# Token scatters spread over the following batch, and a later place for the second half of the result scatters, in a fused decoder layer

## The chip, the cores and the metric

One core of a Trainium2 chip. The metric is the device time of one launch in microseconds (us). In the text PE is TensorE, DVE is VectorE, ACT is ScalarE, POOL is GpSimd and SP is SyncE, which here only issues DMAs.

## What is computed

A decoder layer over 8 batches of 256 tokens with 128 features, in float32:

```python
x = x + attn(layernorm(x))              # rmsnorm, 16 heads of 64, causal softmax, sigmoid gates, Wout
x = x + retention(layernorm(x), ctx)    # 16 heads of 8, causal decay, K and V are the context
x = x + ffn(layernorm(x))               # 12 experts, top 3 of 12, hidden 512, gelu
# ffn: logits = x @ Wg; top-3, softmax over the three; y_e = gelu(x @ Wup[e] + bup[e]) @ Wdown[e] + bdown[e]
#      the result is the sum of the three y_e with their weights
```

## The kernel before, in words

**Attention and retention.** The outer loop runs over the 8 batches, and in a batch over 8 steps `s`, one for a pair of heads. Every engine has a program of its own, ordered by hand; semaphores tie them together, and each engine works its program strictly in order. On PE a step is `scores(s)` (L763: two mask matmuls, then eight for the logits), `qk_of(s+1)` (L743), `turn(s-1)` (L783: six transposes of probabilities, then two of `rg`, the gate over the softmax sum) and `weigh(s-2)` (L800). The mask for the second head of `scores(s)` waits until ACT has read the second head of step s-1 (`a_PA`, L772); ACT's `probs(s)` (L599) waits for DVE's `maxima(s)` (L1102). So logits, maxima, exponentials and the next logits form a ring, and PE's other work of a step lies inside it.

The work is pipelined over batches: while batch `cur` is in attention, the batch before, `prev`, is in retention. DVE forms its normalised rows `xn2` in step 3 (`first_residual`, L1148). POOL turns them into queries (`queries`, L478, three kinds of multiplication ending in `qt`), PE forms the state sums into bank `xb` (`state`, L861: two halves in step 4, two in step 5), DVE multiplies each half by the queries (`read_state`, L1160, tile `prod`) and POOL sums the products (`retained`, L465, lines 472 to 476). `deviation` (L1143) is a chain of 12 tiny DVE instructions for an inverse square root; each waits for the one before. The one into `brs` stands at the end of step 4, ahead of `ratio(4)` (L1112), which makes `rg`; its value is first read in `second_residual` in step 6 (L1176).

In steps 0 and 1 of the batch after that (`older`), DVE routes the tokens (`choose`, `route_b`, `route_c`) and POOL copies them to `packed` (`pack`, L488), forms the outer products of the next context (`outer`, L451, two multiplications of 128x1024, L463) and then scatters the tokens, with weight and result row, to the table of their experts in device memory (`dispatch`, L497): six indirect DMAs of 128 rows, which `pace` spreads by waits. `carry` (L484) is a one-column multiplication that takes the waits. Only then come the queries of the next batch.

In the last batch POOL makes its keys before the queries of batch 6, and its outer products (`kv_last`, L540) between the two halves of `retained`; DVE lays the early plan of the expert tiles in three parts after steps 2, 3 and 4 (`early_plan`, L1346).

**Experts.** 35 tiles of 256 rows, each with one expert; `EARLY` = 7 tiles are full after six batches and are started before the last two batches are scattered. For a tile n SP loads `wup`, `wdn` and the rows `xg` (`load`, L341) into one of `DEPTH` = 6 buffers, in that order, all three on one semaphore; a buffer is free once the tile six places before has its results (`f_y`, L345). PE turns the rows (`turn_tokens`), multiplies (`up`, `down`); ACT applies gelu; DVE splits operands and copies the result rows (`tokens`, L1376), then adds the bias and multiplies by the weight, read from `xg` (`results`, L1387). In DVE's program `tokens(n+1)` precedes `results(n-1)`. POOL scatters each tile's results in two indirect DMAs of 128 rows (L557 to L566), all of them after the last token scatter. A row copy waits until both scatters of the tile six places before have landed (L1384).

At the end SP reads the results back, DVE adds them, and SP stores the output.

Of the kernel before, what the change touches and what calls it, by code (L numbers as in the profile page):

```python
# [11 lines left out]
ALU = mybir.AluOpType  # L12
# [3 lines left out]
P = 128  # L16
B, S, D = 8, 256, 128
T = S // P
# [60 lines left out]
def decoder(nc, x, ctx, norm_w, wq, wkv, wout, wg, f_wg, f_wup, f_bup, f_wdown, f_bdown, tables, out):  # L79
    with ExitStack() as stack:  # L80
# [128 lines left out]
        row_i = sb("row_i", [P, DEPTH, HALVES], I32)  # L209
        bdn_sb = sb("bdn_sb", [P, E, D])  # L210
# [50 lines left out]
        ld_e = [sem(f"ld_e{u}") for u in range(DEPTH)]  # L261
        scattered = [sem(f"scattered{u}") for u in range(DEPTH)]
# [17 lines left out]
        pe_CNT, v_hit, v_filled, v_slot, v_pad, v_first, v_plan, v_fin = (sem(n) for n in ("pe_CNT", "v_hit", "v_filled", "v_slot", "v_pad", "v_first", "v_plan", "v_fin"))  # L280
        f_T, f_hi, f_w, f_xg, f_up, f_gelu, f_dn, f_y, f_out = (
# [38 lines left out]
        def _(sp):  # L320
# [20 lines left out]
            def load(n, table, k):  # L341
                u = n % DEPTH
                if n >= DEPTH:

                    sp.wait_ge(f_y, n - DEPTH + 1)  # L345
                r = sp.value_load(table[0:1, 0, k:k + 1], min_val=0, max_val=E * CAP)
                e = sp.value_load(table[0:1, 1, k:k + 1], min_val=0, max_val=E - 1)
                sp.dma_start(wup_sb[:, u, :], f_wup[bass.ds(e, 1)].rearrange("a p n -> p (a n)")).then_inc(ld_e[u], 16)
                sp.dma_start(wdn_sb[:, u, :, :], dn_v[bass.ds(e, 1)].rearrange("a p c d -> p (a c) d")).then_inc(ld_e[u], 16)
                if n == 0:  # L350

                    sp.wait_ge(dispatched, (1 + (B - 2) * T * TOPK) * 16)
                if n == EARLY:

                    sp.wait_ge(dispatched, (1 + B * T * TOPK) * 16)
                sp.dma_start(xg[:, u, :, :], xs[bass.ds(r, SLOTS), :].rearrange("(a p) w -> p a w", p=P)).then_inc(ld_e[u], 16)

# [34 lines left out]
        def _(pool):  # L392
# [104 lines left out]
            def dispatch(b, pace=None):  # L497
                if b == B - 1:
                    pool.wait_ge(padded, E * 16)
                pool.wait_ge(v_slot, at(b, 1, 1))  # L500
                pool.wait_ge(p_pack, at(b, 1, 1))
                carry(1)
                for n in range(T * TOPK):
                    if pace is not None and n:
                        pace(n)
                        carry(3 + n)
                    t, k = divmod(n, TOPK)
                    pool.indirect_dma_start(  # L508
                        out=xs, out_offset=bass.IndirectOffsetOnAxis(ap=slot_i[:, t, k:k + 1], axis=0),
                        in_=packed[:, t, k, :], in_offset=None).then_inc(dispatched, 16)  # L510
# [6 lines left out]

            outer(0)
            with pool.Fori(0, B - 2) as i:
                queries((i, 0))  # L520
                for t in range(T):
                    retained((i, 0), t)
                keep((i, 0))
                pack((i, 0))
                outer((i, 1))

                def pace(n):
                    cur = (i, 2)
                    if n in (1, 4):
                        pool.wait_ge(v_nm, at(cur, PAIRS, 3 + n // 4))  # L530
                    if n in (2, 5):
                        pool.wait_ge(a_P, at(cur, PAIRS, 3 + n // 4))
                    if n == 3:
                        pool.wait_ge(v_norm, at(cur, PAIRS, 1))

                dispatch((i, 0), pace)
            keys(B - 1, B - 2, 4)
            queries(B - 2, 8)
            retained(B - 2, 0)
            for t in range(T):  # L540
                products(t, kv_last).then_inc(p_kv, 1)
            retained(B - 2, 1)
            keep(B - 2)
            pack(B - 2)

            def pace_last(n):
                if n == 2:
                    queries(B - 1)
                    retained(B - 1, 0)
                if n == 5:  # L550
                    keep(B - 1)

            dispatch(B - 2, pace_last)
            pack(B - 1)
            dispatch(B - 1)

            for n in range(TILES):  # L557
                u = n % DEPTH
                pool.wait_ge(p_cell, n + 1)
                pool.wait_ge(f_y, n + 1)  # L560
                carry(3).then_inc(p_cell, 1)
                for a in range(HALVES):
                    pool.indirect_dma_start(  # L563
                        out=ys, out_offset=bass.IndirectOffsetOnAxis(ap=row_i[:, u, a:a + 1], axis=0),
                        in_=y_sb[:, u, a, :], in_offset=None,
                        bounds_check=TOPK * N - 1, oob_is_err=False).then_inc(scattered[u], 16)  # L566


        @block.scalar
        def _(act):  # L570
# [126 lines left out]
            def up_high(n):  # L697
                u = n % DEPTH
                act.wait_ge(ld_e[u], (n // DEPTH + 1) * 48)
                act.activation(wup_hi[:, n % 2, :], wup_sb[:, u, :], ACT.Copy).then_inc(f_w, 1)  # L700
# [26 lines left out]
        def _(pe):  # L727
# [183 lines left out]
            def step(cur, prev, nxt, older, s):  # L911
# [22 lines left out]
                if (w := lagged(cur, prev, s, 2)) and (cur is not None or s < 2):  # L934
                    weigh(*w)
                if s == 3 and nxt is not None:
                    pe.wait_ge(a_qk, at(cur, PAIRS, s + 2))
                    x_T(nxt)
                if cur is not None:
                    if s == 1:  # L940
                        values(cur, prev)
# [23 lines left out]
            def turn_tokens(n):  # L965
                u = n % DEPTH
                pe.wait_ge(ld_e[u], (n // DEPTH + 1) * 48)
                wait(pe, f_xg, n)
                for a in range(HALVES):
                    ins = pe.transpose(ffn_T[:, a * P:(a + 1) * P], xg[:, u, a, 0:D], ident[:, :])  # L970
                ins.then_inc(f_T, 1)
# [13 lines left out]
            def down(n):  # L985
# [4 lines left out]
                if n == 2:  # L990
                    pe.wait_ge(v_ret, B * 4)
                for a in range(HALVES):
                    for k in range(HC):
                        ins = pe.matmul(ffn_out(n)[:, a * D:(a + 1) * D], hT[:, n % 2, k, a * P:(a + 1) * P],  # L994
                                        wdn_sb[:, u, k, :], start=(k == 0), stop=(k == HC - 1))
# [34 lines left out]
        def _(dve):  # L1030
# [208 lines left out]
            def step(cur, prev, nxt, older, s, link):  # L1239
                if (w := lagged(cur, prev, s, 1)) and (s != 2 if cur is not None else s < 1):  # L1240
                    ratio(*w, link)
# [30 lines left out]
                if prev is not None:  # L1272
                    if s in (4, 5):
                        read_state(prev, s - 4, 1)
                    if s == 4:
                        deviation(link, brs)
# [99 lines left out]
            def tokens(n):  # L1376
# [8 lines left out]
                dve.tensor_copy(row_i[:, u, :], xg[:, u, :, D].bitcast(I32))  # L1385

            def results(n):  # L1387
# [8 lines left out]
                for a in range(HALVES):  # L1396
                    ins = dve.tensor_scalar(y_sb[:, u, a, :], y_sb[:, u, a, :], xg[:, u, a, D + 1:D + 2], None, ALU.mult)
# [84 lines left out]
```

## Time and profile before

| | |
|---|---|
| three runs | 536.22, 539.34, 539.9 us; median 539.34 us |
| the profiled execution | 538.27 us, of which 536.5 us lie between its first and last instruction |
| PE, DVE, ACT, POOL busy | 89%, 74%, 64%, 52% of the span |
| mean granted clock of PE | 0.975 of 2.4 GHz |

The span has four parts: the start and batch 0 (to about 65 us), six periods of the loop over batches (to 330 us), the last batch with the head of the experts (to about 430 us), and the experts' tiles at an even pace with the final sums. "Idle before, and who ended it" stands in square brackets at the end of a timeline row. Line numbers are those of the kernel before.

### The profile page before, as it was taken

How to read it: one execution, taken by the hardware profiler on the slowest of the kernel's cores; microseconds unless marked ns; L12 is line 12 of the kernel's file. 1: busy time of each engine (PE TensorE's matmuls, PEld its weight loads, DVE VectorE, ACT ScalarE, POOL GpSimd, SP SyncE). 2: the span in 40 equal slices, each digit the busy share in tenths (PEclk: the TensorE clock that was granted, in tenths of full speed). 3: DMA queues.
4: the chain of work that ended last, by engine and by line, in shares of the span. 5: the costliest groups of instructions: out<-in, count | busy, mean ns of one | idle time of the engine just before them, and what ended most of it. 6: DMA issues, size and time to landing. Idle time of an engine off the chain costs nothing.

```text
span 536.5 us, 12676 instructions
## 1 busy us (share of the span) xinstructions
PE 474.9 (89%) x3683; PEld 391.8 (73%) x3683; DVE 397.3 (74%) x1324; ACT 340.7 (64%) x1012; POOL 279.9 (52%) x432
## 2 busy tenths in 40 slices
PE   2889999998999999899899999858895799999991
PEld 1767786886786677678587677636675799999990
DVE  4665477887887887898788888877799465555557
ACT  3558865865875776586587577426445577777760
POOL 3400014286288258438618726852464876666664
PEclk9989999999999999999999999978998999999996
DMA  8200000000000001000000000007654887787776
GB/s 273 93 2 1 1 1 2 1 25 15 0 15 25 0 0 40 0 0 30 10 0 15 25 0 11 30 1 197 170 169 101 224 250 220 210 231 214 225 208 164
DMA packets 58196, 42.87 MB, mean 80 GB/s; under 512 B 5059, under 2 KB 51447, under 8 KB 58160
## 3 DMA queue, kind: packets, MB, share of 16 engines
q1 hardware_dynamic: 53904, 35.42, 24.0%
q0 software_dynamic: 3824, 6.49, 3.6%
q10 hardware_dynamic: 432, 0.53, 0.4%
q8 instruction: 16, 0.26, 0.2%
q14 instruction: 20, 0.16, 0.1%
HBM read 31.70 MB, written 12.16 MB: 82 GB/s over the span
## 4 chain that ended last, share of the span: by engine, by line
PE 47%; DVE 24%; issue 10%; POOL 10%; ACT 5%; DMA 2%; SPq 1%; DVEq 1%; POOLq 0%; ACTq 0%
PE zb L740 6%; PE sc L779 5%; PE ob L994 5%; PE zb L994 5%; POOL tokens_by_expert L508 4%; PE ob L808 4%; PE sc L740 4%; PE tb_a L740 3%; DVE nmx L1106 3%; PE xb L882 3%; DVE prod L1169 2%; PE xb L857 2%; PE tb_b L740 2%; POOL spare_p L486 2%; PE tb_a L792 2%
## 5 line engine op out<-in xcount | busy, mean ns | idle before, releaser
L597 ACT ACTIVATE qk<-zb 128x512 f32<-128x512 f32 x64 | 38.3, 598 | 78.0 <-PE zb L740 78.0
L563 POOL DMA_INDIRECT results_by_token<-y_sb,row_i x70 | 69.7, 996 | 25.7 <-issue 24.7
L486 POOL TENSOR_TENSOR spare_p<-tri 128x1 f32<-128x1 f32 x94 | 25.2, 269 | 103.2 <-DVE xn L1187 66.9
L604 ACT ACTIVATE p_sb<-sc,nmx 128x128 f32<-128x128 f32 x128 | 47.1, 368 | 30.3 <-DVE nmx L1106 29.6
L779 PE MATMUL sc<-qk 64*128 64x256 f32 (+1 forms) x512 | 61.5, 360 | 0.2 <-ACT qk L597 0.2
L606 ACT ACTIVATE p_sb<-sc,nmx 128x256 f32<-128x256 f32 x128 | 61.1, 477 | 0.0
L508 POOL DMA_INDIRECT tokens_by_expert<-packed,slot_i x48 | 53.5, 1114 | 8.5 <-issue 6.9
L779 PEld LDWEIGHTS sc<-qk 64*128 64x128 f32 x512 | 45.7, 193 | 16.0 <-issue 10.4
L808 PE MATMUL ob<-pT,v_sb 128*64 128x256 f32 (+1 forms) x512 | 56.1, 340 | 0.9 <-DVE oT L1124 0.9
L808 PEld LDWEIGHTS ob<-pT,v_sb 128*64 128x64 f32 x512 | 31.2, 136 | 19.7 <-issue 8.6
L1106 DVE TENSOR_REDUCE nmx<-sc 128x2 f32<-128x512 f32 x64 | 43.5, 680 | 0.0
L1124 DVE TENSOR_TENSOR oT<-ob,pT 128x256 f32<-128x256 f32 x64 | 26.9, 420 | 22.2 <-PE ob L808 22.2
L472 POOL TENSOR_TENSOR sum<-prod 128x256 f32<-128x256 f32 x30 | 21.9, 729 | 39.4 <-DVE prod L1169 39.4
L1119 DVE TENSOR_TENSOR rg<-rr,gate 128x256 f32<-128x256 f32 x64 | 39.4, 615 | 2.2
L613 ACT ACTIVATE pT<-tb_b 128x512 f32<-128x512 f32 x64 | 39.8, 622 | 0.0
L613 ACT ACTIVATE pT<-tb_a 128x512 f32<-128x512 f32 x64 | 39.2, 612 | 0.4 <-PE tb_b L797 0.4
L740 PE MATMUL zb<-xT_hi,wqk_hi 128*128 128x256 f32 x112 | 37.3, 333 | 1.4 <-ACT xN_hi L585 1.4
L994 PE MATMUL zb<-wdn_sb,hT 128*128 128x128 f32 x288 | 36.4, 281 | 0.1
L1169 DVE TENSOR_TENSOR prod<-xb,qt 128x512 f32<-128x512 f32 x30 | 20.7, 689 | 19.9 <-PE xb L882 11.2
L693 ACT ACTIVATE hT<-sc,bup_sb 128x256 f32<-128x256 f32 x72 | 28.4, 475 | 10.9 <-PE sc L740 10.9
L994 PEld LDWEIGHTS zb<-wdn_sb,hT 128*128 128x128 f32 x288 | 35.1, 198 | 0.3 <-ACT hT L693 0.3
L439 POOL TENSOR_TENSOR kq<-xn,tab 128x256 f32<-128x256 f32 x8 | 6.0, 744 | 54.9 <-DVE xn L1140 54.7
(272 smaller groups left out, 1457.7 us busy)
## 6 DMA issues: line engine op xcount, KB each, us to landing
wup_sb<-in_L_ffn_Wup SPq DMA_DIRECT2D x35, 256.0 KB, 2.8
wdn_sb<-in_L_ffn_Wdown SPq DMA_DIRECT2D x35, 256.0 KB, 3.4
xg<-tokens_by_expert SPq DMA_DIRECT2D x35, 130.0 KB, 3.3
tokens_by_expert<-padding SPq DMA_DIRECT2D x12, 260.0 KB
results_by_token<-y_sb,row_i POOLq DMA_INDIRECT x70
wkv_sb<-in_L_attn_Wkv SPq DMA_DIRECT2D x2, 512.0 KB, 6.3
ctx_b<-in_ctx SPq DMA_DIRECT2D x8, 128.0 KB, 2.1
out<-x_all SPq DMA_DIRECT2D x4, 256.0 KB, 2.3
```

Of the source, the lines that this page charges most:

```text
L508: pool.indirect_dma_start(out=xs, out_offset=bass.IndirectOffsetOnAxis(ap=slot_i[:, t, k:k + 1], axis=0), in_=packed[:, t, k, :], in_offse ...
L563: pool.indirect_dma_start(out=ys, out_offset=bass.IndirectOffsetOnAxis(ap=row_i[:, u, a:a + 1], axis=0), in_=y_sb[:, u, a, :], in_offset=None,
L597: act.activation(qk[:, :, :].rearrange("p h j -> p (h j)"), zb[:, :], ACT.Copy).then_inc(a_qk, 1)
L604: act.activation(p_sb[:, w, h, 0:P], sc[:, k, S:S + P], ACT.Exp, bias=nmx[:, w, 0, n:n + 1], accum_out=total[:, w, 0, h:h + 1])
L606: act.activation(p_sb[:, w, h, P:3 * P], sc[:, k, 0:S], ACT.Exp, bias=nmx[:, w, 1, n:n + 1], accum_out=total[:, w, 1, h:h + 1]).then_inc(a ...
L613: ins = act.activation(pT[:, s % 2, h, :], tb[h][:, :], ACT.Copy)
L740: ins = pe.matmul(o, lhs[l], rhs[m], start=(n == 0), stop=(last and n == 2), skip_group_check=True)
L779: ins = pe.matmul(sc[:, score_bank(w, h), o:o + n], qk[r, 0, t * P:(t + 1) * P], qk[r, 1, 0:n], start=False, stop=(t == 0), skip_group_che ...
L808: ins = pe.matmul(ob[h * DH:(h + 1) * DH, t * P:S], v_sb[:, t, 2 * s + h, :], pT[:, s % 2, h, t * S:(2 + t) * P], start=(t == 0), stop=(t ...
L994: ins = pe.matmul(ffn_out(n)[:, a * D:(a + 1) * D], hT[:, n % 2, k, a * P:(a + 1) * P], wdn_sb[:, u, k, :], start=(k == 0), stop=(k == HC ...
L1106: dve.tensor_reduce(nmx[:, w, 1, :], sc[:, w:w + 2, 0:S], AX.X, ALU.max, negate=True).then_inc(v_nm, 1)
L1119: dve.tensor_tensor(rg[:, s % 2, :, :].rearrange("p t (h d) -> p t h d", h=2), bc(rr[:, :, :], 3, DH), bc(gate[:, :, 2 * s:2 * s + 2], 3, ...
```

## The change

- A batch's six token scatters are dealt out: three at once (`first_half`, the second after `scale_out(0)`, the third after `maxima(3)` of the running batch), then the queries of the next batch, then one scatter after the queries and one after each half of `retained`. The last-batch code is changed alike, and the result scatters of tiles 0 and 1 are put among the scatters of batch 6, before those of batch 7.
- DVE: `deviation(brs)` moves from the end of step 4 to the end of step 5; `ratio(5)` is done just before it, no longer at the head of step 6.
- PE: in step 3 the transposes for the next batch (`x_T`) stand before `weigh(1)`.
- Loads: `wup` and `xg` go when the row copy of the tile six places before is done (`f_row`; the weight is copied out as well), `wdn` after them, when that tile's `down` is done, on a semaphore of its own.
- The second result scatter of tiles 2 to 31 waits for the row copy of the tile three places on.

```diff
@@ load (SP)
-                    sp.wait_ge(f_y, n - DEPTH + 1)
+                    sp.wait_ge(f_row, n - DEPTH + 1)
...
                 sp.dma_start(wup_sb[:, u, :], f_wup[bass.ds(e, 1)].rearrange("a p n -> p (a n)")).then_inc(ld_e[u], 16)
-                sp.dma_start(wdn_sb[:, u, :, :], dn_v[bass.ds(e, 1)].rearrange("a p c d -> p (a c) d")).then_inc(ld_e[u], 16)
...
                 sp.dma_start(xg[:, u, :, :], xs[bass.ds(r, SLOTS), :].rearrange("(a p) w -> p a w", p=P)).then_inc(ld_e[u], 16)
+                if n >= DEPTH:
+                    sp.wait_ge(f_dn, n - DEPTH + 1)
+                sp.dma_start(wdn_sb[:, u, :, :], dn_v[bass.ds(e, 1)].rearrange("a p c d -> p (a c) d")).then_inc(ld_d[u], 16)
@@ GpSimd
+            def first_half(b, cur):
+                begin(b)
+                send(b, 0)
+                pool.wait_ge(v_norm, at(cur, PAIRS, 1))
+                carry(4)
+                send(b, 1)
+                pool.wait_ge(v_nm, at(cur, PAIRS, 4))
+                carry(5)
+                send(b, 2)
+
+            def batch(b, older):
+                queries(b)
+                if older is not None:
+                    send(older, 3)
+                for t in range(T):
+                    retained(b, t)
+                    if older is not None:
+                        send(older, 4 + t)
+                keep(b)
+                pack(b)
+                outer(after(b))
+                first_half(b, after(after(b)))
...
             keys(B - 1, B - 2, 4)
             queries(B - 2, 8)
+            send(B - 3, 3)
             retained(B - 2, 0)
+            send(B - 3, 4)
             for t in range(T):
                 products(t, kv_last).then_inc(p_kv, 1)
             retained(B - 2, 1)
+            send(B - 3, 5)
             keep(B - 2)
             pack(B - 2)
...
+            def scatter(n):
                 u = n % DEPTH
                 pool.wait_ge(f_y, n + 1)
+                hold()
                 for a in range(HALVES):
+                    if a and n > 1 and n + 3 < TILES:
+                        pool.wait_ge(f_row, n + 4)
+                        hold()
                     pool.indirect_dma_start(
...
+            begin(B - 2)
+            for n in range(3):
+                send(B - 2, n)
+            queries(B - 1)
+            send(B - 2, 3)
+            retained(B - 1, 0)
+            scatter(0)
+            send(B - 2, 4)
+            keep(B - 1)
+            send(B - 2, 5)
+            scatter(1)
+            pack(B - 1)
+            dispatch(B - 1)
+            for n in range(2, TILES):
+                scatter(n)
@@ step (VectorE)
-                if (w := lagged(cur, prev, s, 1)) and (s != 2 if cur is not None else s < 1):
+                if (w := lagged(cur, prev, s, 1)) and (s not in (2, 6) if cur is not None else s < 1):
                     ratio(*w, link)
...
                 if prev is not None:
                     if s in (4, 5):
                         read_state(prev, s - 4, 1)
-                    if s == 4:
+                if cur is not None and s == 5:
+                    ratio(cur, 5, link)
+                if prev is not None:
+                    if s == 5:
                         deviation(link, brs)
@@ tokens, results (VectorE)
                 dve.tensor_copy(row_i[:, u, :], xg[:, u, :, D].bitcast(I32))
+                dve.tensor_copy(weight[:, u, :], xg[:, u, :, D + 1]).then_inc(f_row, 1)
...
-                    ins = dve.tensor_scalar(y_sb[:, u, a, :], y_sb[:, u, a, :], xg[:, u, a, D + 1:D + 2], None, ALU.mult)
+                    ins = dve.tensor_scalar(y_sb[:, u, a, :], y_sb[:, u, a, :], weight[:, u, a:a + 1], None, ALU.mult)
```

`begin` is the head of the old `dispatch` (its waits and a `carry`), `send(b, n)` one of its scatters, `hold` a `carry` on the ring of `p_cell`. `up_high` and `turn_tokens` now wait for two loads (32) in place of three (48), and `down` waits for `ld_d`.

## Rows read from the trace of the kernel before

In the view by stretch the columns are: stretch, length, busy time of PE, of PE's weight loads, of DVE, ACT and POOL (with instructions), granted clock of PE, DMA share, GB/s. In the timelines: start and duration in us, engine, line, operation, output and inputs.

**Rows 1.** Busy time by stretch (us): first and last loop period, last batch, experts.
```profile
64.72:108.44 43.72, 42.10 (x330) 32.72 (x330) 34.06 (x116) 30.88 (x100) 13.71 (x26) 1.00 0.00 1
285.75:330.08 44.33, 41.96 (x329) 32.59 (x329) 37.06 (x125) 30.82 (x100) 25.45 (x40) 1.00 0.04 12
330.08:384.00 53.92, 42.37 (x308) 32.43 (x308) 42.68 (x144) 25.38 (x77) 29.28 (x44) 0.91 0.31 84
440.00:480.00 40.00, 40.00 (x352) 40.00 (x351) 23.25 (x71) 28.50 (x70) 25.17 (x36) 1.00 0.82 225
```
**Rows 2.** Timeline of PE in the loop period from 197.08 us: stalls, and step 7.
```profile
215.47 0.50 PE L882 MATMUL xb<-kv_hi,tri_r 128*128 128x512 f32 x1 [0.73 <-DVE prod L1169]
...
220.55 0.33 PE L797 MATMUL tb_a<-ident,rg 128*128 128x128 f32 x1 [0.77 <-DVE rg L1119]
...
222.08 0.50 PE L882 MATMUL xb<-kv_hi,tri_r 128*128 128x512 f32 x1 [0.29 <-DVE prod L1169]
...
227.24 0.92 PE L779 MATMUL sc<-qk 64*128 64x256 f32 x8
```

**Rows 3.** Timeline of POOL in the same period: start of the queries, a retained sum.
```profile
211.93 0.75 POOL L439 TENSOR_TENSOR kq<-xn,tab 128x256 f32<-128x256 f32 x1
...
224.08 0.73 POOL L472 TENSOR_TENSOR sum<-prod 128x256 f32<-128x256 f32 x1 [0.39 <-DVE prod L1169]
```

**Rows 4.** Timeline of DVE in the same period: `xn2`, both deviations, `ratio(5)`, `maxima(6)`.
```profile
209.68 0.48 DVE L1140 TENSOR_SCALAR xn<-x1b,bmv 128x128 f32<-128x128 f32 x2
...
216.84 0.25 DVE L1145 TENSOR_SCALAR brs<-bmv 128x2 f32<-128x2 f32 x1
...
219.86 0.18 DVE L1118 RECIPROCAL rr<-total 128x4 f32<-128x4 f32 x1
...
224.12 0.97 DVE L1119 TENSOR_TENSOR rg<-rr,gate 128x256 f32<-128x256 f32 x1
...
225.35 0.68 DVE L1106 TENSOR_REDUCE nmx<-sc 128x2 f32<-128x512 f32 x1
...
229.60 0.16 DVE L1145 TENSOR_SCALAR brs<-bmv 128x2 f32<-128x2 f32 x1
...
231.76 0.16 DVE L1047 SCALAR_TENSOR_TENSOR brs<-nwt,nwy 128x2 f32<-128x2 f32 x1
```

**Rows 5.** Timeline of POOL in the first loop period, which has no scatters.
```profile
77.89 0.73 POOL L439 TENSOR_TENSOR kq<-xn,tab 128x256 f32<-128x256 f32 x1 [53.63 <-DVE xn L1140]
```

**Rows 6.** Timeline of the last batch: POOL's outer products, DVE, PE.
```profile
354.51 3.86 POOL L463 TENSOR_TENSOR wkv_sb<-kt,ctx_b 128x1024 f32<-128x1024 f32 x2
354.62 1.86 DVE L1045 SCALAR_TENSOR_TENSOR nwa<-nwy 128x2 f32<-128x2 f32 x1
...
356.51 1.88 DVE L1046 SCALAR_TENSOR_TENSOR nwt<-nwa,brs 128x2 f32<-128x2 f32 x1
...
361.89 0.33 PE L797 MATMUL tb_a<-ident,rg 128*128 128x128 f32 x1 [4.35 <-DVE rg L1119]
```

**Rows 7.** Timelines of POOL and DVE in the last batch: a scatter beside a small instruction.
```profile
343.98 0.99 POOL L508 DMA_INDIRECT tokens_by_expert<-packed,slot_i  x1 [0.15 <-issue]
...
344.37 0.73 DVE L1353 TENSOR_TENSOR ahead<-ends,whole 128x12 f32<-128x12 f32 x1
```

**Rows 8.** Timelines of SP, PE and DVE: loading the first tiles, and tiles 6 and 9.
```profile
364.48 0.37 SPq L356 DMA_DIRECT2D xg<-tokens_by_expert  x1
...
375.46 0.38 PE L970 MATMUL sc<-ident,xg 128*128 128x128 f32 x2
...
429.86 0.44 PE L970 MATMUL sc<-ident,xg 128*128 128x128 f32 x2 [1.25 <-DMA xg<-tokens_by_expert]
...
421.67 0.17 DVE L1385 COPY row_i<-xg 128x2 int32<-128x2 int32 x1 [3.63 <-DMA results_by_token<-y_sb,row_i]
```

**Rows 9.** Timelines of DVE and POOL among the tiles at an even pace.
```profile
444.04 0.42 DVE L1394 TENSOR_TENSOR y_sb<-ob,bdn_sb 128x256 f32<-128x256 f32 x1 [1.34 <-PE ob L994]
...
445.14 0.19 POOL L486 TENSOR_TENSOR spare_p<-tri 128x1 f32<-128x1 f32 x1 [0.36 <-DVE y_sb L1397]
```

More of the change, by code:

```diff
@@ L209, in decoder @@
         row_i = sb("row_i", [P, DEPTH, HALVES], I32)
+        weight = sb("weight", [P, DEPTH, HALVES])
         bdn_sb = sb("bdn_sb", [P, E, D])
@@ L261, in decoder @@
         ld_e = [sem(f"ld_e{u}") for u in range(DEPTH)]
+        ld_d = [sem(f"ld_d{u}") for u in range(DEPTH)]
         scattered = [sem(f"scattered{u}") for u in range(DEPTH)]
@@ L280, in decoder @@
         pe_CNT, v_hit, v_filled, v_slot, v_pad, v_first, v_plan, v_fin = (sem(n) for n in ("pe_CNT", "v_hit", "v_filled", "v_slot", "v_pad", "v_first", "v_plan", "v_fin"))
+        f_row = sem("f_row")
         f_T, f_hi, f_w, f_xg, f_up, f_gelu, f_dn, f_y, f_out = (
@@ L495, in pack, with send, begin @@
                 ins.then_inc(p_pack, 1)
-            def dispatch(b, pace=None):
+            def send(b, n):
+                t, k = divmod(n, TOPK)
+                pool.indirect_dma_start(
+                    out=xs, out_offset=bass.IndirectOffsetOnAxis(ap=slot_i[:, t, k:k + 1], axis=0),
+                    in_=packed[:, t, k, :], in_offset=None).then_inc(dispatched, 16)
+            def begin(b):
                 if b == B - 1:
@@ L502, in dispatch @@
                 carry(1)
+            def dispatch(b):
+                begin(b)
                 for n in range(T * TOPK):
[L504 to L510, printed above, removed]
+                    send(b, n)
             def keep(b):
@@ L516, in keep @@
                 pool.tensor_copy(x_all[:, bass.ds(tile_of(b, 0), T), :], x2b[:, :, :]).then_inc(p_keep, 1)
-            outer(0)
[L519 to L536, printed above, removed]
+            def first_half(b, cur):
+                begin(b)
+                send(b, 0)
[17 more added lines that the diff above has]
+                first_half(b, after(after(b)))
+            outer(0)
+            batch(0, None)
+            with pool.Fori(0, B - 3) as i:
+                batch((i, 1), (i, 0))
             keys(B - 1, B - 2, 4)
             queries(B - 2, 8)
+            send(B - 3, 3)
             retained(B - 2, 0)
+            send(B - 3, 4)
             for t in range(T):
@@ L542, in _, with hold @@
             retained(B - 2, 1)
+            send(B - 3, 5)
             keep(B - 2)
             pack(B - 2)
[L546 to L557, printed above, removed]
+            cells = [0]
+            def hold():
+                cells[0] += 1
+                pool.wait_ge(p_cell, cells[0])
+                carry(3).then_inc(p_cell, 1)
+            def scatter(n):
                 u = n % DEPTH
-                pool.wait_ge(p_cell, n + 1)
                 pool.wait_ge(f_y, n + 1)
-                carry(3).then_inc(p_cell, 1)
+                hold()
                 for a in range(HALVES):
+                    if a and n > 1 and n + 3 < TILES:
+                        pool.wait_ge(f_row, n + 4)
+                        hold()
                     pool.indirect_dma_start(
@@ L698, in up_high @@
                 u = n % DEPTH
-                act.wait_ge(ld_e[u], (n // DEPTH + 1) * 48)
+                act.wait_ge(ld_e[u], (n // DEPTH + 1) * 32)
                 act.activation(wup_hi[:, n % 2, :], wup_sb[:, u, :], ACT.Copy).then_inc(f_w, 1)
@@ L933, in step @@
                     logits(prev)
-                if (w := lagged(cur, prev, s, 2)) and (cur is not None or s < 2):
-                    weigh(*w)
                 if s == 3 and nxt is not None:
@@ L938, in step @@
                     x_T(nxt)
+                if (w := lagged(cur, prev, s, 2)) and (cur is not None or s < 2):
+                    weigh(*w)
                 if cur is not None:
@@ L966, in turn_tokens @@
                 u = n % DEPTH
-                pe.wait_ge(ld_e[u], (n // DEPTH + 1) * 48)
+                pe.wait_ge(ld_e[u], (n // DEPTH + 1) * 32)
                 wait(pe, f_xg, n)
@@ L991, in down @@
                     pe.wait_ge(v_ret, B * 4)
+                pe.wait_ge(ld_d[u], (n // DEPTH + 1) * 16)
                 for a in range(HALVES):
```

## The prediction

> **What bounds the kernel now.** I read the busy time by stretch first. In a steady loop period PE is busy 42.0 of 44.33 us at the full clock of 2.4 GHz; among the even tiles 40.00 of 40.00 [rows 1]. So PE sets the pace in both, and an engine beside it matters only where PE stands still: 2.3 us in a loop period, and 11.5 us in the last batch's stretch, 53.92 long and at a mean clock of 0.91. Then I read PE's timeline for the stalls. Three make up most of a steady period's idle time: 0.73 before the second state half (DVE's `prod` is late), 0.77 before the turning of `rg`, 0.29 before the last state half [rows 2]. The first goes back to POOL: `xn2` is written by about 210.1 [rows 4], but POOL scatters until 211.9 and only then starts the queries [rows 3]. The other two go back to DVE, whose `deviation` holds it from 216.84 to 219.86, ahead of `ratio(4)` [rows 4]. In the first loop period no scatters precede the queries, which start when `xn2` is ready [rows 5]; that period takes 43.72, 0.61 less than a steady one [rows 1]. Scatters in the way of the queries therefore cost about 0.6 a period.
>
> **The scatters before the queries.** Three remain ahead of them. The first goes as before; the second waits for `scale_out(0)`, the third for `maxima(3)`. The part of `maxima(3)` on 512 columns ends some 1.2 us before `xn2` begins, so the last of the three, at 1.0 to 1.25 with its `carry`, ends at about 210, as `xn2` does. The queries start 1.8 us earlier than 211.93, and the 0.73 goes. The other three go among `queries` and `retained`, where POOL has room: a period has 25.45 us of POOL work [rows 1]. Behind the waits in `first_half` stand only the third scatter and the queries, so the waits cost nothing unless `maxima(3)` is late.
>
> **Deviation, moved.** Its old place costs 0.77 + 0.29, and both go. What is late next? Take out the three stalls and a few tenths of restarting, 2.0 in all, and PE starts the last state half at 222.08 - 2.0 = 220.1. In the old order `maxima(6)` ends at 225.35 + 0.68 = 226.03, which is 3.95 after that start; the 3.95 contain the product and a `ratio(5)` that took 0.97 because a retained sum began 0.04 before it [rows 2 to 4]. Now `deviation` stands between `ratio(5)` and `maxima(6)`. Undisturbed it takes 231.76 + 0.16 + 0.04 - 229.60 = 2.36 [rows 4]; I add 0.2 for a scatter beside it: 2.56. `maxima(6)` then ends at 220.1 + 3.95 + 2.56 = 226.6. From its end to the logits of step 7 there were 227.24 - 226.03 = 1.21 (half of ACT's `probs(6)`, then the mask). The logits come at 227.8, 0.55 later than before. PE has only its own work of step 6 to fill that ring, and stalls for it. From there on DVE and PE keep their old distances, so a steady period gets 0.5 longer. Low end: `ratio(5)` is not disturbed and neither is `deviation`, 0.55 + 0.2 less: -0.3. High end: `deviation` as long as in its old place, 219.86 - 216.84 = 3.02: +1.0. I take +0.5. The first period never had the 0.6 to lose: +1.1. Five steady periods and the first: **+3.6** (-1.2 to +6.6). `x_T` before `weigh(1)` gives nothing: ACT reads it after other work of its step, and `weigh` is followed by a DVE already busy.
>
> The scatter beside `deviation` is priced from a row of the last batch: a DVE instruction of 12 columns began 0.39 after a scatter and lasted 0.73, until just after the scatter's end [rows 7]. The Trainium skill, "SBUF — State Buffer", section "Who interferes with whom", says that DVE and GpSimd share one port pair as an exclusive lock, but infers that an instruction with two SBUF inputs takes only the read side, which the writing of descriptors doesn't need. By that inference the scatter would cost `deviation` nothing, and the loops would come to 6 x 0.2 = 1.2 less. The row speaks against the inference.
>
> **The last batch.** Here POOL's two outer products of 1.93 each hold up one link of `deviation`, 1.86 and 1.88 in place of 0.16, and PE waits 4.35 for `rg` [rows 6]. `deviation` leaves this place, but the ten instructions of the plan's third part and `ratio(4)` stay, and the products move too. The queries end 1.75 earlier; two scatters then stand among them and the first half of `retained`, so the products start near 354 again. The plan starts near 351 and, held up by sums of 0.73 like the one in [rows 3], needs until about 354.5. I expect it to meet the products once more, with two links held: `rg` at 358.3 in place of 361.8, 3.5 earlier. Then `deviation` takes back 2.56 in front of `maxima(6)`: **-1.0**. Low end: the plan just gets through, `rg` at 355: -5. High end: everything meets as before and `deviation` comes on top: +0.5.
>
> The first expert load now waits longer: its rows want batch 5's last scatter, which POOL sends only after both halves of `retained`. That load was issued at 364.48 and PE wants it at 375.46 [rows 8]. I place it near 368, with landing some 3 later, so it stays hidden by 4 us; the five loads queued behind it on SP, and the padding behind those, slip with it by up to 1 us against their users. If the cover were gone, PE would stand for the excess.
>
> **Head of the experts.** Result scatters 0 and 1 fill POOL gaps before batch 7's token scatters, whose own chain (results of the routing, six scatters, landing) is unchanged. DVE's waits for landed results go, 3.63 at the longest [rows 8], but PE at that time waits for the rows of tiles 7 and 9, not for DVE. `xg` ahead of `wdn` is issued some 0.5 earlier, against PE's stall of 1.25 at tile 9 [rows 8]. Against it: result scatters beside the last routing chain, up to 0.5. **-0.4** (-1.5 to +1).
>
> **Even tiles and end.** PE is full, so an earlier load buys nothing. The weight copy, about 0.17, falls into DVE's idle 1.34 a tile [rows 9]. The new wait on POOL holds the second scatter, and behind it the next tile's. `tokens(n+3)` follows `results(n)` directly in DVE's order and takes 1.2, while POOL is still at the first scatter for 1.7, so it waits for nothing; its extra `carry`, 0.19, fits into the idle 0.36 a tile [rows 9]. The last three tiles have no wait. **0** (to +2 if POOL falls behind).
>
> **Sum.** 3.6 - 1.0 - 0.4 = +2.2 on the profiled 538.27 (span 536.5): 540.5. That execution lies 1.07 below the median of 539.34, so 541.5 is the forecast.
>
> **Rivals.**
> 1. *The ring closes in time* (faster). If the retained sum misses `ratio(5)`, and the plan gets through ahead of the products, the loop gives -1.2, the last batch -5, the head -1.5: 531.6. For it: the products' start and the plan's end are within 1 us of each other. Against: in the trace the sum begins right beside `ratio(5)`, both released by the same product [rows 3, 4].
> 2. *Deviation in the ring costs its full contended length* (slower). If POOL's sums and scatters hold it to 3.02, a period gets 1.0 longer, the loop +6.6, the last batch +0.5: 546.4. It decides once `maxima(6)` ends over 0.7 us later than its old place in the period. For it: `retained` now has scatters between its halves, so it runs beside `deviation`. Against: links beside the shorter sums of 0.4 were hardly held up.
> 3. *The scatters and waits move work that was hidden anyway* (no change). The stalls taken and those added are equal, and the end stays near 539.3. For it: PE's 42.0 of 44.33 leaves little for anyone.
>
> **Chances.** Forecast 0.40, rival 1 0.26, rival 2 0.20, rival 3 0.14. A measurement of this kernel tells about 1%, 5.4 us, from no change. Rival 1 is faster by more than that; rival 2 and the upper end of the forecast are slower by more, 0.22; the rest, 0.52, is the same. The forecast's own range is 538 to 545; the range to rivals 1 and 2 is 531 to 547.
>
> **What would show it.** Right: a steady period of 44.6 to 45.2; no PE stall at the second state half or at `rg` in step 5, and one of 2 to 3 us at the logits of step 7, put down to ACT; queries that start with `xn2`; products that again stretch two DVE links in the last batch; even tiles at PE 40.00 of 40. Wrong: a period below 44, or PE waiting in step 5 still; a stall at tile 0's rows; POOL behind among the even tiles.

## The result, and the profile after

The changed kernel takes 554.56 us (median of 10 runs, 548.83 to 557.05); the kernel before, run beside it, takes 537.87. The ratio is 1.0292, with a 95% interval of 1.0252 to 1.0332. The forecast was 541.5 with a range of 531 to 547, so it is wrong in size and in its bounds. The profiled execution took 555.39, with a span of 553.6.

All of the loss is in the loop. The first `values` product of a batch, PE's row at 64.72 in the kernel before, is a mark that returns each period. From the first such mark to the seventh there were 265.36 us before and are 283.53 now: **+18.2**. From there to the end there were 206.4 before (536.5 - 330.08) and are 206.3 now; the start, up to the first mark, is 1.0 shorter (63.76 against 64.72).

Busy time by stretch, of after: four of the six loop periods and a stretch among the even tiles (columns as in [rows 1]; the granted clock is the third number from the end).

```profile
63.76:111.77 48.01, 44.71 (x330) 35.09 (x330) 35.26 (x116) 30.59 (x100) 13.85 (x26) 0.93 0.00 1
...
159.36:207.07 47.71, 44.67 (x329) 35.09 (x329) 37.50 (x125) 30.54 (x100) 23.15 (x37) 0.93 0.04 11
207.07:253.37 46.30, 43.27 (x329) 33.66 (x329) 37.39 (x125) 30.54 (x100) 23.12 (x37) 0.96 0.04 11
...
299.71:347.29 47.58, 44.54 (x330) 35.01 (x330) 37.44 (x125) 30.54 (x100) 23.14 (x37) 0.93 0.04 11
...
460.00:500.00 40.00, 40.00 (x352) 40.00 (x352) 22.96 (x81) 28.43 (x70) 28.16 (x48) 1.00 0.84 244
```

Read the second and third columns together. In [rows 1] PE was busy 42 us of a 44.3 us period. Now the same 329 instructions keep it busy for 43.3 to 44.7, and it stands still for 3.0, where a steady period had 2.2 to 2.4. Over the six periods busy time grew by 12.5 and idle time by 5.6. Work that takes longer with the same instructions means a slower engine: the granted clock of a period, 1.00 before, is 0.93 to 0.96. The even tiles are as they were.

Where in the period? PE's timeline at step 7 of the period from 159.36, and of the next, from 207.07:

```profile
189.82 0.39 PE L808 MATMUL sc<-mask,ident 128*128 128x256 bf16 x1 [2.54 <-ACT p_sb L641]
190.15 1.65 PE L814 MATMUL sc<-qk 64*128 64x256 f32 x8
...
197.37 0.92 PE L814 MATMUL sc<-qk 64*128 64x256 f32 x8
...
234.72 0.28 PE L808 MATMUL sc<-mask,ident 128*128 128x256 bf16 x1
237.55 0.40 PE L808 MATMUL sc<-mask,ident 128*128 128x256 bf16 x1 [2.54 <-ACT p_sb L641]
237.87 1.65 PE L814 MATMUL sc<-qk 64*128 64x256 f32 x8
```

The three stalls of [rows 2] are gone, and one of 2.54 has come at the mask of step 7, put down to ACT's `probs(6)`. The eight `scores` products behind it take 1.65; the same eight took 0.92 in [rows 2] and take 0.92 again at 197.37. Busy time by short stretches shows the clock itself, first round the stall at 237.55, then round the one at 189.82:

```profile
231.00:234.90 3.90, 3.90 (x34) 2.95 (x33) 3.39 (x13) 1.14 (x3) 2.48 (x4) 1.00 0.00 0
234.90:237.50 2.60, 0.10 (x1) 0.00 (x0) 2.37 (x9) 0.92 (x5) 0.34 (x2) 0.98 0.08 26
237.50:240.80 3.30, 3.25 (x15) 2.64 (x16) 2.85 (x13) 1.77 (x6) 0.18 (x1) 0.50 0.00 0
240.80:253.30 12.50, 12.24 (x103) 9.51 (x102) 10.29 (x46) 10.71 (x39) 4.47 (x8) 1.00 0.00 0
...
189.80:193.10 3.30, 3.28 (x15) 2.66 (x16) 2.85 (x13) 1.75 (x6) 0.15 (x1) 0.50 0.00 0
193.10:196.40 3.30, 3.30 (x18) 3.26 (x18) 1.79 (x12) 2.99 (x13) 0.00 (x0) 0.50 0.00 0
196.40:207.00 10.60, 10.34 (x87) 7.66 (x83) 8.55 (x35) 7.72 (x29) 4.47 (x8) 1.00 0.00 0
```

PE runs at the full 2.4 GHz up to the stall, and at 1.2 GHz (0.50) behind it: for some 3 us in the periods of 46.3, for some 6 us in those of 47.6 to 48.0, always after a stall of 2.53 to 2.55. In one of the six, from 253.37, it falls only some 1.4 us behind the stall, so that the `scores` products there still take 0.92. The Trainium skill, "TensorE: Matmul & The Clock Gate", section "What's actually happening", says that a hardware monitor gates PE's clock by how busy PE has been, and names two states, 1.2 and 2.4 GHz; the stretches of 0.50 and 1.00 agree.

What makes `probs(6)` late is in the timelines of DVE and then POOL, which answer to [rows 3, 4]:

```profile
231.97 0.97 DVE L1155 TENSOR_TENSOR rg<-rr,gate 128x256 f32<-128x256 f32 x1
232.87 0.36 DVE L1181 TENSOR_SCALAR brs<-bmv 128x2 f32<-128x2 f32 x1
...
234.06 0.16 DVE L1083 SCALAR_TENSOR_TENSOR nwy<-nwt,nwy 128x2 f32<-128x2 f32 x1
...
235.24 0.16 DVE L1083 SCALAR_TENSOR_TENSOR brs<-nwt,nwy 128x2 f32<-128x2 f32 x1
235.52 0.42 DVE L1141 TENSOR_REDUCE nmx<-sc 128x2 f32<-128x256 f32 x1
235.86 0.68 DVE L1142 TENSOR_REDUCE nmx<-sc 128x2 f32<-128x512 f32 x1
```

```profile
218.92 0.98 POOL L505 DMA_INDIRECT tokens_by_expert<-packed,slot_i  x1 [0.15 <-issue]
220.23 0.72 POOL L445 TENSOR_TENSOR kq<-xn,tab 128x256 f32<-128x256 f32 x1 [0.33 <-DVE xn L1176]
...
231.94 0.73 POOL L478 TENSOR_TENSOR sum<-prod 128x256 f32<-128x256 f32 x1 [1.36 <-DVE prod L1205]
...
233.74 0.98 POOL L505 DMA_INDIRECT tokens_by_expert<-packed,slot_i  x1 [0.16 <-issue]
```

The twelve links of `deviation`, 232.87 to 235.4, stand between `ratio(5)` and `maxima(6)`. The queries now start with `xn2`, at 220.23, once the third scatter is done.

### The profile page after: what moved, and what is told of

Read it like the earlier page. It is cut to its first block, busy times and chain, and to the rows that moved or that the text cites. A ratio compares the mean times of both kernels' runs of the same rounds, so it can differ in the third digit from the quotient of the medians.

```text
span 553.6 us, 12718 instructions
## 1 busy us (share of the span) xinstructions
PE 485.7 (88%) x3683; PEld 402.7 (73%) x3683; DVE 401.9 (73%) x1359; ACT 338.8 (61%) x1012; POOL 271.6 (49%) x439
## 4 chain that ended last, share of the span: by engine, by line
PE 60%; DVE 18%; ACT 9%; issue 6%; POOL 5%; DMA 1%; DVEq 0%; ACTq 0%; POOLq 0%; SPq 0%
PE zb L775 8%; PE sc L814 7%; PE ob L843 6%; PE ob L1030 5%; PE zb L1030 5%; PE xb L892 5%; PE sc L775 4%; PE xb L917 4%; PE tb_a L775 3%; PE tb_a L827 3%; PE tb_b L827 3%; PE tb_b L775 3%; ACT p_sb L641 3%; ACT pT L648 2%; ACT p_sb L639 2%
## 5 line engine op out<-in xcount | busy, mean ns | idle before, releaser
L492 POOL TENSOR_TENSOR spare_p<-tri 128x1 f32<-128x1 f32 x101 | 20.5, 203 | 150.8 <-DVE xn L1223 83.0
L581 POOL DMA_INDIRECT results_by_token<-y_sb,row_i x70 | 70.9, 1012 | 23.7 <-POOL spare_p L492 18.6
L814 PE MATMUL sc<-qk 64*128 64x256 f32 (+1 forms) x512 | 64.5, 374 | 0.2 <-ACT qk L632 0.2
L814 PEld LDWEIGHTS sc<-qk 64*128 64x128 f32 x512 | 47.7, 202 | 17.6 <-issue 12.6
L843 PE MATMUL ob<-pT,v_sb 128*64 128x256 f32 (+1 forms) x512 | 57.5, 346 | 0.7 <-DVE oT L1160 0.7
L505 POOL DMA_INDIRECT tokens_by_expert<-packed,slot_i x48 | 48.5, 1010 | 8.9 <-issue 7.9
L808 PE MATMUL sc<-mask,ident 128*128 128x256 bf16 x128 | 28.0, 289 | 20.5 <-ACT p_sb L641 20.5
L1155 DVE TENSOR_TENSOR rg<-rr,gate 128x256 f32<-128x256 f32 x64 | 42.8, 669 | 2.2
L827 PE MATMUL tb_a<-ident,p_sb 128*128 128x128 f32 x192 | 34.4, 291 | 0.4 <-ACT pT L648 0.4
L827 PE MATMUL tb_b<-ident,p_sb 128*128 128x128 f32 x192 | 33.9, 289 | 0.0
```

What stands on the lines that cost most here:

```text
L505: pool.indirect_dma_start(out=xs, out_offset=bass.IndirectOffsetOnAxis(ap=slot_i[:, t, k:k + 1], axis=0), in_=packed[:, t, k, :], in_offse ...
L581: pool.indirect_dma_start(out=ys, out_offset=bass.IndirectOffsetOnAxis(ap=row_i[:, u, a:a + 1], axis=0), in_=y_sb[:, u, a, :], in_offset=None,
L814: ins = pe.matmul(sc[:, score_bank(w, h), o:o + n], qk[r, 0, t * P:(t + 1) * P], qk[r, 1, 0:n], start=False, stop=(t == 0), skip_group_che ...
L827: pe.transpose(tb[h][:, k * P:(k + 1) * P], p_sb[:, s % 2, h, k * P:(k + 1) * P], ident[:, :])
L843: ins = pe.matmul(ob[h * DH:(h + 1) * DH, t * P:S], v_sb[:, t, 2 * s + h, :], pT[:, s % 2, h, t * S:(2 + t) * P], start=(t == 0), stop=(t ...
L1155: dve.tensor_tensor(rg[:, s % 2, :, :].rearrange("p t (h d) -> p t h d", h=2), bc(rr[:, :, :], 3, DH), bc(gate[:, :, 2 * s:2 * s + 2], 3, ...
```

## The experiments

The theory from the two traces: **ring and clock**. `deviation(brs)` in the ring of scores, `maxima`, `probs` makes the stall, which by itself costs what was forecast, and the lower clock behind the stall costs the rest. The rivals: the dealt-out scatters slow the loop; the stall's length alone is the loss; the loads, the new wait or the order of `x_T` matter.

**Deviation back in its old place.** The kernel after, with

```diff
-                if cur is not None and s == 5:
-                    ratio(cur, 5, link)
-                if prev is not None:
-                    if s == 5:
+                    if s == 4:
                         deviation(link, brs)
```

and `ratio(5)` at the head of step 6 again.

> Theory (ring and clock): the kernel after, but with deviation(brs) back at the end of step 4 and ratio(5) back at the head of step 6. If deviation between ratio(5) and maxima(6) makes the 2.54 us stall of PE at the mask of step 7, and that stall the fall of the clock, both go: loop periods of 43.6 to 44.0, loop clock back to 0.97 or more, total 531 to 536. Rival (dealt-out scatters and the new order on GpSimd make the loop slow): periods stay at 46 to 48, total 550 to 556. Rival (loads, result scatters' wait): the loop is not touched by these, so they can only keep the total high with short periods.

Measured: 536.61 us, ratio to the kernel before 0.9956 (0.9926 to 0.9987). The loop takes 261.49. One period by stretch:

```profile
151.88:195.38 43.50, 42.12 (x329) 32.68 (x329) 36.94 (x125) 30.78 (x100) 23.07 (x37) 1.00 0.04 12
```

The stall and the slow clock went. All other parts of the change together are worth 0.84 a steady period (44.34 - 43.50), a little better than I expected: they take away the stall of 0.73 at the second state half. The total stands 0.6 over my range: from the loop's end to the end it takes 2.6 longer than before, and there the last batch has a stall of 7.16 at `rg` in place of 4.35, and a granted clock of 0.88 over its first 53.92 us in place of 0.91. The dealt-out scatters are not the cause of the longer loop.

**Only the move of deviation.** The kernel before, with the DVE edit of the change and nothing else:

```diff
-                    if s == 4:
+                if cur is not None and s == 5:
+                    ratio(cur, 5, link)
+                if prev is not None:
+                    if s == 5:
                         deviation(link, brs)
```

> Theory (ring and clock): the kernel before, and of the change only the move of deviation(brs) and ratio(5) to the end of step 5. The stall at step 7 must come alone by this: periods of 46 to 48 us, granted clock of a loop period 0.93 to 0.96, total 553 to 560 (the last batch a few us later than after, since its queries and scatters are as before). Rival (dealt-out scatters): periods stay at 44.3, total 537 to 541.

Measured: 549.73 us, ratio 1.0204 (1.0139 to 1.0268), less than I expected. Two of its loop periods by stretch, then the stalls of both on PE's timeline:

```profile
157.08:204.18 47.10, 43.27 (x329) 34.08 (x329) 37.47 (x125) 30.56 (x100) 25.46 (x40) 0.96 0.04 11
204.18:249.82 45.64, 41.96 (x330) 32.73 (x330) 37.27 (x125) 30.66 (x100) 25.44 (x40) 1.00 0.04 12
```

```profile
188.34 0.28 PE L773 MATMUL sc<-mask,ident 128*128 128x256 bf16 x1 [2.54 <-ACT p_sb L606]
...
222.55 0.50 PE L882 MATMUL xb<-kv_hi,tri_r 128*128 128x512 f32 x1 [0.73 <-DVE prod L1169]
...
235.44 0.28 PE L773 MATMUL sc<-mask,ident 128*128 128x256 bf16 x1 [2.54 <-ACT p_sb L606]
```

The same stall comes from this edit alone. Here it is followed by the lower clock in four of the six periods and not in the other two, which take 45.6: 1.3 over before, with the stall of 0.73 still there. So the edit makes the stall; whether and how long the clock falls after it differs from one period to the next.

**The same wait, with PE busy over it.** The kernel after, where in the loop the first mask product of step 7 is done 24 times, each from the start:

```diff
-                    pe.matmul(sc[:, score_bank(w, h), P:P + S]...
+                    for _ in range(spin if h == 0 else 1):
+                        pe.matmul(sc[:, score_bank(w, h), P:P + S]...
...
-                    scores(cur, s)
+                    scores(cur, s, 24 if prev is not None and nxt is not None and s == 7 else 1)
```

> The kernel after, where the loop's first mask product of step 7 is done 24 times in place of once, each time from the start with the same result, so that PE computes over most of the 2.8 us that it else waits for probs(6). The wait stays as long as it is. Theory (ring and clock): with no long stop the clock stays at its full level; periods of 44.8 to 45.8, granted clock of a loop period 0.99 or more, total 539 to 545, that is near the forecast that had no clock in it. Rival (the length of the stall alone, or something else that slows PE): periods stay at 46.3 to 48, total 552 to 557.

Measured: 543.02 us, ratio 1.0081 (1.0052 to 1.0110). Two periods by stretch, and PE's timeline at step 7:

```profile
63.80:108.94 45.14, 44.51 (x353) 34.87 (x353) 34.98 (x116) 30.75 (x100) 13.89 (x26) 1.00 0.01 1
...
198.68:243.54 44.86, 44.46 (x352) 34.86 (x352) 37.23 (x125) 30.70 (x100) 23.20 (x37) 1.00 0.04 12
```

```profile
226.34 3.11 PE L809 MATMUL sc<-mask,ident 128*128 128x256 bf16 x25
229.38 0.92 PE L815 MATMUL sc<-qk 64*128 64x256 f32 x8
```

The x25 are the 24 products and the mask of the second head. This settles it. Products whose result is overwritten at once make the kernel 11.5 us faster than after. `probs(6)` comes no earlier for them (the read of its second head starts 29.87 into the period in both kernels); the `scores` products of step 7 start 229.38 - 198.68 = 30.70 into the period (30.80 after, 30.16 before). But behind the wait they take 0.92, not 1.65. The loop takes 269.46, so of the 18.2 the lower clock is 14.1. The other 4.1 is the late ring less what the rest of the change saves in the loop.

**Deviation in a gap of DVE.** In after, DVE stands idle for 1.32 and 0.69 in step 5, on both sides of `scale_out(3)`:

```profile
230.05 0.42 DVE L1160 TENSOR_TENSOR oT<-ob,pT 128x256 f32<-128x256 f32 x1 [1.32 <-PE ob L843]
...
231.16 0.69 DVE L1205 TENSOR_TENSOR prod<-xb,qt 128x512 f32<-128x512 f32 x1 [0.69 <-PE xb L917]
```

The kernel after, with `ratio(5)` at the head of step 6 again and

```diff
                     if s in (4, 5):
                         read_state(prev, s - 4, 0)
+                    if s == 5:
+                        deviation(link, brs)
...
-                if cur is not None and s == 5:
-                    ratio(cur, 5, link)
-                if prev is not None:
-                    if s == 5:
-                        deviation(link, brs)
```

> The kernel after, with deviation(brs) in step 5 between the first state product and scale_out(3), where DVE idles 1.32 and then 0.69 us; ratio(5) at the head of step 6. Theory (ring and clock): of deviation's 2.36 some 2.0 lie in idle time, so maxima(6) is at most 0.4 late, no stall over 1 us is left, periods of 43.0 to 43.8 at the full clock, total 528 to 534, faster than the kernel before. Rival (any place ahead of maxima(6) holds up the ring): a stall at the second or the last state half or at step 7 of over 1.5 us, periods over 45, total over 542.

Measured: 530.52 us, ratio 0.9837 (0.9779 to 0.9895). One period by stretch, and its stalls on PE's timeline:

```profile
194.22:237.40 43.18, 42.19 (x329) 32.69 (x329) 37.61 (x125) 30.65 (x100) 23.12 (x37) 1.00 0.04 12
```

```profile
221.14 0.33 PE L832 MATMUL tb_a<-ident,rg 128*128 128x128 f32 x1 [0.23 <-DVE rg L1155]
...
223.02 0.28 PE L808 MATMUL sc<-mask,ident 128*128 128x256 bf16 x1 [0.42 <-ACT p_sb L641]
```

Stalls of 0.23 and 0.42 are the largest left. This version beats both kernels. Run again beside the next three:

> The same kernel as e4_dev_in_gap, beside the three that follow: 529 to 532, ratio to the kernel before 0.980 to 0.988.

Measured: 532.79 us, ratio 0.9877 (0.9835 to 0.9919), its median 0.8 over what I expected.

**That placement alone.** The kernel before, with the same move of `deviation` and no other edit.

> The kernel before, and of all changes only deviation(brs) put into step 5 between the first state product and scale_out(3); scatters, loads and waits as before. Theory (the place of deviation decides, the scatters are worth 0.8 a period by themselves): the stalls of 0.77 and 0.29 go, that of 0.73 stays, a stall of about 0.4 at step 7 is new; periods of 43.6 to 44.2 at the full clock, total 532 to 537. Rival (the gap is there only because the scatters were dealt out): periods of 44.3 or more, total 537 or more.

Measured: 532.66 us, ratio 0.9888 (0.9832 to 0.9944). One period by stretch, and stalls on PE's timeline:

```profile
150.56:194.37 43.81, 42.18 (x329) 32.72 (x330) 37.54 (x125) 30.71 (x100) 25.45 (x40) 1.00 0.04 12
```

```profile
168.92 0.50 PE L882 MATMUL xb<-kv_hi,tri_r 128*128 128x512 f32 x1 [0.72 <-DVE prod L1169]
...
179.98 0.28 PE L773 MATMUL sc<-mask,ident 128*128 128x256 bf16 x1 [0.42 <-ACT p_sb L606]
```

The gap exists without the dealt-out scatters too. The placement is worth 0.53 a period, the rest of the change another 0.6 on top of it (43.81 to 43.20).

**Deviation behind maxima(6).** The kernel after, with `ratio(5)` at the head of step 6 again and

```diff
                     if s == 6:
+                        deviation(link, brs)
                         second_residual(prev, link)
```

> The kernel after with deviation(brs) in step 6 behind maxima(6), directly ahead of second_residual; ratio(5) at the head of step 6. Theory (only DVE's idle time is free; in steps 6 and 7 it has none): the scores and probs of step 6 come in time, so no stall at the mask of step 7, but ratio(6) and maxima(7) come late instead: a stall of PE of 1.5 to 2.5 at the turning of rg(6) or at the mask after it, clock falling behind it, periods of 44.8 to 47.5, total 540 to 554. Rival (only maxima(6) is critical): periods of 43.0 to 43.6, total 528 to 533.

Measured: 539.44 us, ratio 1.0006 (0.9977 to 1.0036). One period by stretch, and the stall on PE's timeline:

```profile
152.61:197.02 44.41, 42.32 (x329) 32.72 (x329) 36.89 (x125) 30.98 (x99) 23.15 (x37) 1.00 0.04 12
```

```profile
183.79 0.43 PE L924 MATMUL xb<-ident,xc 128*128 128x128 f32 x2 [1.31 <-DVE xc L1176]
```

My place was wrong: PE waits for `xc`, the next result of the chain that `deviation` now delays, not for `rg`. The stall is 1.31, the clock stays at 1.00 behind it, and the period is that of before. So my expectation was wrong in the stall, the clock and the time (540 to 554), and the rival (only `maxima(6)` is critical) is wrong too.

**The remaining edits, one at a time**, each undone in the version with `deviation` in the gap: the wait of the second result scatter (and its `carry`) taken out; the loads in the order and with the wait of before; `x_T` behind `weigh(1)`.

```diff
-                    if a and n > 1 and n + 3 < TILES:
-                        pool.wait_ge(f_row, n + 4)
-                        hold()
```

> e4_dev_in_gap without the wait of a tile's second result scatter for the row copy three tiles on (and without its extra carry). Theory (PE is full among the even tiles and the wait waits for nothing): within 1.0 of e4_dev_in_gap, even tiles at PE 40.00 of 40 in both. Rival (the wait holds POOL behind and the loads or the last tiles with it): 1.5 to 3 faster.

```diff
-                    sp.wait_ge(f_row, n - DEPTH + 1)
+                    sp.wait_ge(f_y, n - DEPTH + 1)
...
+                sp.dma_start(wdn_sb[:, u, :, :], ...).then_inc(ld_d[u], 16)
...
-                if n >= DEPTH:
-                    sp.wait_ge(f_dn, n - DEPTH + 1)
-                sp.dma_start(wdn_sb[:, u, :, :], ...).then_inc(ld_d[u], 16)
```

> e4_dev_in_gap with the loads in the order and with the wait of the kernel before: all three of a tile when the results of the tile six places before are done, wdn ahead of xg. Theory (loads matter only at the head): PE's stalls at the rows of tiles 7 and 9 longer by 0.5 each, total 0.5 to 1.5 longer than e4_dev_in_gap, even tiles unchanged. Rival (the loads are what the expert stage lives on): PE stalls among the even tiles, total 4 or more longer.

```diff
+                if (w := lagged(cur, prev, s, 2)) and (cur is not None or s < 2):
+                    weigh(*w)
                 if s == 3 and nxt is not None:
...
                     x_T(nxt)
-                if (w := lagged(cur, prev, s, 2)) and (cur is not None or s < 2):
-                    weigh(*w)
```

> e4_dev_in_gap with the transposes for the next batch behind weigh(1) again. Theory (that order is worth nothing): loop periods within 0.1 of 43.2, total within 1.0 of e4_dev_in_gap. Rival (weigh(1) ahead keeps DVE and ACT earlier, or x_T early spares ACT a wait): periods differ by 0.3 or more, total by 2 or more.

Measured, beside 532.79 (0.9835 to 0.9919): without the wait 531.10, ratio 0.9856 (0.9820 to 0.9893); loads as before 530.03, ratio 0.9835 (0.9798 to 0.9873); `x_T` behind 531.40, ratio 0.9857 (0.9817 to 0.9898). All three medians lie below that of the run beside them, by 1.7, 2.8 and 1.4, more than the 1.0 that I had allowed for the first and the third; the one without the wait lies where its rival put it. But the intervals overlap, steady periods are 43.18 to 43.22 in all, and the kernel that they are compared with had a median of 530.52 in its first run, 2.3 from its second. So I take none of the three edits to have an effect that these runs can tell from none; a gain of 1 or 2 us from undoing one is not ruled out. I had expected the old loads to be 0.5 to 1.5 slower; that does not show.

## Why the prediction was wrong

**Scatters before queries: right.** "The queries start 1.8 us earlier than 211.93, and the 0.73 goes." The third scatter ends at 219.90, `xn2` at 220.1, the queries start at 220.23, and the stall is gone. Priced at about 0.6 a period, it measured, with the other edits of the loop, 0.84 with `deviation` in its old place and 0.61 with it in the gap.

**The late ring: right, to a tenth.** "Deviation, moved" gave a `ratio(5)` of 0.97 (measured 0.97: the sum began 0.03 before it), a `deviation` of 2.56 (235.24 + 0.16 + 0.04 - 232.87 = 2.57), logits 0.55 later (0.54 where the clock is kept), a stall of 2 to 3 at step 7 put down to ACT (2.54), and a period of +0.5 (+0.53 where the clock is kept). The first period got 1.4 there, forecast 1.1. So the term of the loops was 3.6, and the loops without the lower clock measured 4.1.

**The failed step.** "From there on DVE and PE keep their old distances, so a steady period gets 0.5 longer." PE does not keep its pace behind a stall of 2.54: it goes on at half the clock for 3 to 6 us. The whole loop term came to 18.2, and 14.1 of that is this missing term. No bound held it, since the high end of +1.0 a period varied only the length of `deviation`, and no rival had it.

The trace of before had shown it. Behind the stall of 4.35 in [rows 6], which the prediction used, busy time by short stretches of the kernel before reads

```profile
357.50:361.80 4.30, 0.05 (x1) 0.00 (x0) 3.85 (x18) 0.03 (x1) 0.87 (x1) 1.00 0.00 0
361.90:365.20 3.30, 3.15 (x14) 1.84 (x14) 1.84 (x4) 2.39 (x10) 1.42 (x3) 0.65 0.33 85
```

and the 0.91 of the last batch stood in [rows 1]. The prediction quoted this 0.91, traded stalls of 0.29 to 0.77, behind which PE kept the full clock, for one of 2 to 3, and added both up as idle time only. Nearer to it in length, two stalls of 1.83 and 1.89 in the same batch, which end at 347.80 and 350.93, have a granted clock of 0.50 from inside the second of them until about 356.

**Last batch: the step right, the term not.** `rg` was to come 3.5 earlier. Counted from the last mark it came at 31.81 before and comes at 28.34 now. The meeting with the products is as forecast, though one instruction is held for all of it, not two links. From the timelines of DVE, POOL and PE, which answer to [rows 6]:

```profile
370.44 4.60 DVE L1383 TENSOR_SCALAR first_plan<-rows,base 128x7 int32<-128x7 f32 x1
```

```profile
371.14 3.86 POOL L469 TENSOR_TENSOR wkv_sb<-kt,ctx_b 128x1024 f32<-128x1024 f32 x2
```

```profile
375.63 0.48 PE L832 MATMUL tb_a<-ident,rg 128*128 128x128 f32 x1 [4.83 <-DVE rg L1155]
...
386.13 0.28 PE L808 MATMUL sc<-mask,ident 128*128 128x256 bf16 x1 [1.96 <-ACT p_sb L641]
```

Then the late ring took its part with a stall of 1.96, and the clock again: the 14 us behind it run at 0.76, where the kernel before has 1.00. The last output projection starts 50.67 after the mark (50.33 before): +0.3 in place of -1.0.

**Loads: right. Head: right in its sum.** The first tile's rows are asked for 385.14 - 347.29 = 37.85 after the mark, 34.40 before; 3.45 later, forecast 3.5, and PE turns them at 393.35 without a wait. The stall at tile 9 is gone, that at tile 7 grew to 2.20 from 1.73. From the projection to tile 9 there are 49.07 us, before 49.45: -0.4, as forecast. That it came out to a tenth is in part luck: with the old loads in place of the new ones the kernel was not slower, and the stalls at these tiles differ between two executions of one kernel (at tile 7 0.85 and then none of 0.3 or more, with `deviation` in the gap).

**Even tiles: right.** POOL and DVE among them, answering to [rows 9]:

```profile
460.83 0.99 POOL L581 DMA_INDIRECT results_by_token<-y_sb,row_i  x1 [0.16 <-POOL spare_p L492]
462.17 0.18 POOL L492 TENSOR_TENSOR spare_p<-tri 128x1 f32<-128x1 f32 x1 [0.34 <-DVE y_sb L1437]
```

```profile
461.13 0.42 DVE L1434 TENSOR_TENSOR y_sb<-ob,bdn_sb 128x256 f32<-128x256 f32 x1 [1.41 <-PE ob L1030]
```

The second scatter waits 0.16, for its own `carry`. POOL still idles 0.34 a tile, PE none.

**The rivals.** None came true. `deviation` did not take 3.02 (rival 2), and the mechanism on the slower side that did decide, the clock, was not among them.

**The port.** The prediction held a row of the last batch against the inference of the Trainium skill, "SBUF — State Buffer", section "Who interferes with whom", that a two-input DVE instruction is not hit by the writing of descriptors. Here the links at 233.87 to 234.65 lie beside a scatter (233.74 to 234.72) and take 0.16 each: the inference holds in this place. The instruction at 370.44 in the last batch, which also reads two tiles, speaks the other way, like [rows 7]: it began inside a scatter (370.13 to 371.12) and was not done when that ended. So it stays open when a scatter costs such an instruction something. The 0.2 that I charged to the scatter lies on the first link, 0.36 beside a retained sum (232.74 to 233.2): the amount was right by luck. The same section says that a two-input DVE instruction contends with a GpSimd instruction that reads SBUF; `rg` agrees, 0.97 beside a sum and 0.42 at 238.84 without one.

## What to carry to other kernels

A stall of PE is not priced by its length alone. Before adding one up, look in the trace at hand for stalls of about that length, and read the granted clock of the stretch right behind each: here several stalls of under 0.8 in a period cost only themselves, and one of 2.54 cost up to 2.9 us more by the clock behind it (48.01 against 45.14 for the first period). A chain of small instructions is best moved into time in which its engine idles, next to a wait that the timeline shows; moved by itself in front of a link on which two other engines wait, this chain cost 2% of the kernel; moved by itself into the gap, it gained 1%.

## What was not expected of the hardware

- A stall of 2.53 to 2.55 at the same place was followed by 1.2 GHz for some 6 us, for some 3 us, or, in two periods of the kernel before with only `deviation` moved, not at all. The stalls of 1.31 behind `maxima(6)` were never followed by it, but the pair of 1.83 and 1.89 in the kernel before was. What decides between these was not tried and stays open.
- Products done for nothing, 24 in place of 1, kept the clock up through the wait and made the kernel 11.5 us faster than without them (543.02 against 554.56).
- One DVE instruction of 7 columns was held for 4.60, through the rest of a scatter and both of POOL's products of 1.93. In the kernel before each product held one link [rows 6], so I had counted on DVE getting in between the two.
